# Score matmuls on 128 rows instead of 96, and a bias matmul on 128 rows instead of 64

## The chip, the cores and the metric

The kernel runs as one program on the 8 cores of one Trainium2 chip; each core takes 2 of the 16 graphs and no core talks to another. The metric is the device time of the slowest core in microseconds (us), lower is better. Before the change it is 348.82 us, the median of 3 runs (348.49 to 349.01).

## The reference, cut to what matters

```python
# x: (16, 512, 384), adj: (16, 512, 512); 12 heads of 32
# layer 0: masked attention over the graph, with residual and norm
q, k, v = heads(x @ Wq + bq), heads(x @ Wk + bk), heads(x @ Wv + bv)
scores = einsum('bhqd,bhkd->bhqk', q, k) / sqrt(32) + beta * adj
scores = where(adj > 0, scores, -9e15)
x = layernorm(x + softmax(scores) @ v)
# two graph layers on h = x, then residual and norm
for l in range(2):
    u_left, u_right = h @ (h @ W_left[l].T).T / temper, h @ (h @ W_right[l].T).T / temper
    u = u_left * triu(adj, 0) + u_right * triu(adj, 1).T
    e = exp(u) * adj
    h_lin = h @ W_lin[l].T + b_lin[l]
    h = relu(layer_norm((e / (e.sum(2) + 1e-10)) @ h_lin, ln_a[l], ln_b[l]))
x = layernorm(x + h)
```

## The kernel before

A core's attention is 6 groups (2 graphs by 3 groups of 4 heads) of 16 tiles: a tile is 128 queries against all 512 keys for one head. Operands are split into a high and a low part in fp32r, and most products are summed from three passes (high by high, high by low, low by high). For the scores the three passes lie under each other in the contraction: `q_stack` and `k_stack` hold three blocks of 32 rows for each head, so that one matmul of 96 rows and 512 columns gives a tile. Three pairs of stacks are used in turn. TensorE takes, for each tile in order, the score matmul, four transposes of the tile four places back, and a share of other work (projections, probabilities by v, and in graph 1 the first products of the graph layers). VectorE adds the mask and takes the row's extreme, ScalarE takes the exponential. After tile 96 come four slots (layer 0 for graphs 0 and 1, then layer 1 for graphs 0 and 1, k = 0 to 3); in the two slots of layer 1 each of the four value tiles is nine matmuls of 128 rows and one matmul that adds the bias over 64 rows, of which `pick_parts` has ones in rows 0 and 32 and zeros elsewhere.

Of the kernel before, what the change touches and what calls it, by code (L numbers as in the profile page):

```python
# [20 lines left out]
F32 = mybir.dt.float32  # L21
# [5 lines left out]
BATCH, N, D, H = 16, 512, 384, 12  # L27
NB = BATCH // CORES
P = 128
HD = D // H  # L30
NT = N // P
DC = D // P
HG = P // HD
# [30 lines left out]
def wait(eng, sem, value):  # L64

    if value > 0:
        eng.wait_ge(sem, value)


def gnn_kernel(nc, x, xT, adj, adjT, Wq, bq, Wk, bk, Wv, bv, beta, WT_left, WT_right, WT_lin, b_lin, ln_a, ln_b,  # L70
               ln_a0, ln_b0, out):
    with ExitStack() as ctx:
        build(nc, ctx, x, xT, adj, adjT, Wq, bq, Wk, bk, Wv, bv, beta, WT_left, WT_right, WT_lin, b_lin, ln_a, ln_b,
              ln_a0, ln_b0, out)


def build(nc, ctx, x, xT, adj, adjT, Wq, bq, Wk, bk, Wv, bv, beta, WT_left, WT_right, WT_lin, b_lin, ln_a, ln_b,
# [4 lines left out]
    def sem(name):  # L82
        return ctx.enter_context(nc.semaphore(name))
# [7 lines left out]
    def over(*generations):  # L91

        made = []
        most = max(sum(size(what[1]) for what in buffers) for buffers in generations)
        for buffers in generations[:-1]:
            with ExitStack() as freed:
                made.append([sb(*what, held=freed) for what in buffers])
        made.append([sb(*what) for what in generations[-1]])
        rest = most - sum(size(what[1]) for what in generations[-1])
        if rest:  # L100
            sb("rest_" + generations[0][0][0], [P, rest])
        return made
# [36 lines left out]
        [("m_right", [P, 2, DC, N], F32R)])  # L139
    (bias1, v1), (hT1,) = over([("bias1", [P, NT, N]), ("v1", [P, NT, D])], [("hT1", [P, 2, DC, N], F32R)])  # L140
    (att,), (z,) = over([("att", [P, NT, D])], [("z", [P, NT, D])])
    stack_shape = [3 * HD, HG, N]
    up_names = [[(f"up{u}_{t}", [P, N - t * P]) for t in range(NT)] for u in range(NB)]
    (qs0, ks0), (aT0, *up0), (e_part_last,) = over(
        [("q_stack0", stack_shape, F32R), ("k_stack0", stack_shape, F32R)],
# [11 lines left out]
    b_parts, pick_parts = new[9:]  # L157
# [5 lines left out]
    q_stack, k_stack = (qs0, qs1, qs2), (ks0, ks1, ks2)  # L163
# [18 lines left out]
    adj_first, adj_loaded = sem("adj_first"), [sem(f"adj_loaded{u}") for u in range(NB)]  # L182
    a_loaded = [sem(f"a_loaded{u}") for u in range(NB)]
    ident_ready, consts, masks_ready, ones_ready = sem("ident_ready"), sem("consts"), sem("masks_ready"), sem("ones_ready")

    wq_rest_hi, wq_rest_lo, wk_rest_hi, wk_rest_lo = (sem("wq_rest_hi"), sem("wq_rest_lo"), sem("wk_rest_hi"),
                                                      sem("wk_rest_lo"))
# [33 lines left out]
    r_shift, out_act, out_dve, out_stored = sem("r_shift"), sem("out_act"), sem("out_dve"), sem("out_stored")  # L221

    STACK_DMAS = 3 * HG * 16


    def at(group, t):
# [26 lines left out]
    def stacked_upto(stacked, G):  # L253


        if G < 0:
            return 0
        if stacked is q_stacked:
            return G * STACK_DMAS + 2 * HG * 16
        return G * STACK_DMAS - (HG * 16 if G else 0)  # L260

# [16 lines left out]
    def bank(k, r):  # L278

        if k == 0:  # L280
            return 1 if r < DC else 1 - (r - DC) % 2
        return (k * OUTS + r) % 2
# [16 lines left out]
    def layer(k):  # L299
        return k // NB  # L300

    def value_bank(k, n):
        return ps_last[n] if k == SLOTS - 1 else ps_p[bank(k, VAL + n)]
# [21 lines left out]
    def layer_weight(l, m):  # L325

        return weights[m], l * 3 + m + 1
# [101 lines left out]
    def _(pe):  # L429
# [19 lines left out]
        def attention_scores(T):  # L449
            G, t = divmod(T, SUBS)  # L450
            n, j = divmod(t, HG)
            if T < HG:
                if T == 0:
                    pe.wait_ge(q_stacked, stacked_upto(q_stacked, 0))
                pe.wait_ge(placed_act, HG + j + 1)
                pe.wait_ge(placed_dve, HG + j + 1)
            elif t == 0:
                pe.wait_ge(q_stacked, stacked_upto(q_stacked, G))
                pe.wait_ge(k_stacked, stacked_upto(k_stacked, G))
                if G == 1:  # L460
                    pe.wait_ge(placed_act, 3 * HG)
            wait(pe, masked, T - 2)
            if T == 2:
                pe.wait_ge(v_out, NT)
            nc.tensor.matmul(ps_s[T % 3][:, :], q_stack[G % 3][:, j, n * P:(n + 1) * P], k_stack[G % 3][:, j, :],  # L465
                             start=True, stop=True).then_inc(s_done, 1)
# [69 lines left out]
        def share(T):  # L536

            G, t = divmod(T, SUBS)
            for n, (_, tiles) in enumerate(PE_V):
                for part in range(3):  # L540
                    if tiles[part] == T:
                        part_of_v(n, part)
            for group, tiles in PE_Q.items():
                if T in tiles:
                    part_of_q(group, tiles.index(T))
            for group, tiles in PE_K.items():
                if T in tiles:
                    part_of_k(group, tiles.index(T))
            if T in PE_O:
                if G + 2 < GROUPS:  # L550
                    pe.wait_ge(q_lo, G + 3)
                if G == GROUPS - 1:
                    pe.wait_ge(p_lo, DC + 4)
                transpose_o(G - 1)
            if t in PE_PV[0]:
                times_v(G, 0, PE_PV[0].index(t))
            if t in PE_PV[1] and G:
                times_v(G - 1, 1, PE_PV[1].index(t))
# [54 lines left out]
        def value(k, n):  # L613
            r = VAL + n
            w, split = layer_weight(layer(k), 2)
            if n == 0:
                pe.wait_ge(wl_lo, split)
            if k == SLOTS - 1 and n >= 2:
                pe.wait_ge(c_read, k * NT)
            else:  # L620
                pe.wait_ge(p_lo, k * OUTS + r - 1)
            if k == 0 and n == 3:
                pe.wait_ge(normed, GROUPS)
            n_mm = 0
            for s, t in PASSES:
                for h in range(DC):
                    n_mm += 1
                    last = nc.tensor.matmul(value_bank(k, n)[:, 0:D], hT[k % 2][:, s, h, n * P:(n + 1) * P],  # L628
                                            w[:, t, h, :], start=(n_mm == 1), stop=(n_mm == 9 and layer(k) == 0))
            if layer(k):  # L630
                pe.wait_ge(b_lo, 1)
                last = nc.tensor.matmul(value_bank(k, n)[:, 0:D], pick_parts[0:2 * HD, :], b_parts[0:2 * HD, :],  # L632
                                        start=False, stop=True)
            last.then_inc(p_done, 1)

# [55 lines left out]
        for T in range(TILES):  # L691
            attention_scores(T)
            if T >= HG:
                transpose_p(T - HG)
            share(T)
            if T in PE_FEATURES0:
                features(0, PE_FEATURES0.index(T))
            for s, first in enumerate(PE_SIDES0):
                if first <= T < first + 3:
                    side(0, DC + s, T - first)  # L700

        transpose_p(TILES - 4)
        transpose_p(TILES - 3)
        value(0, 0)
        transpose_p(TILES - 2)
        transpose_p(TILES - 1)
        value(0, 1)
        for m in range(NT):
            times_v(GROUPS - 1, 1, m)
        value(0, 2)  # L710
        pe.wait_ge(p_lo, VAL + 2)
        transpose_o(GROUPS - 1)
# [605 lines left out]
    def _(pool):  # L1318
        def split_x(u, c):
            pool.wait_ge(x_hi, u * DC + c + 1)  # L1320
            nc.gpsimd.tensor_tensor(xs[:, 1, c, :], x_raw[:, c, :], xs[:, 0, c, :].bitcast(F32),
                                    ALU.subtract).then_inc(x_lo, 1)
# [67 lines left out]
        def inverse_std(u, i):  # L1390
# [10 lines left out]
            for n in tiles:  # L1401
# [2 lines left out]
            last.then_inc(r_shift, 1)  # L1404


        pool.memset(ident[:, :], 0.0).then_inc(ident_ready, 1)
        pool.wait_ge(ident_ready, 1)
        pool.affine_select(out=ident[:, :], in_=ident[:, :], compare_op=ALU.not_equal, fill=1.0, base=0,
                           pattern=[[-1, P]], channel_multiplier=1).then_inc(ident_ready, 1)  # L1410
        split_x(0, 2)
        pool.memset(tri_low[:, :], 1.0).then_inc(masks_ready, 1)
        pool.wait_ge(masks_ready, 1)
# [2 lines left out]
        pool.wait_ge(masks_ready, 2)  # L1416
        nc.gpsimd.tensor_scalar(tri_up[:, :], tri_low[:, :], -1.0, 1.0, ALU.mult, ALU.add)
        nc.gpsimd.tensor_copy(pick_low[:, :], tri_low[:, :]).then_inc(masks_ready, 1)
        pool.wait_ge(wk_rest_hi, 1)
        nc.gpsimd.tensor_tensor(w_k[:, 1, :, P:D], wk_stage[:, :, P:D], w_k[:, 0, :, P:D].bitcast(F32),  # L1420
                                ALU.subtract).then_inc(wk_rest_lo, 1)
# [79 lines left out]
```

## Time and profile before

| what | value |
|---|---|
| time, median of 3 | 348.82 us |
| span of the profiled execution (core 7, the slowest) | 345.7 us |
| spans of the 8 cores | 343.1 to 345.7 us |
| PE busy (matmuls) | 312.2 us, 90% |
| DVE busy | 244.1 us, 71% |
| ACT busy | 189.6 us, 55% |
| POOL busy | 128.0 us, 37% |
| granted TensorE clock, mean of core 7 | 0.983 |
| PE in 45 to 100 us / 100 to 170 us | busy 54.3 of 55 / 67.8 of 70 us |
| POOL: memset of `ident`, 128 x 128 | starts at 0.79 us, takes 0.20 us |
| POOL: memset of one column, 128 x 1 | takes 0.10 us |
| POOL: idle 1.5 to 8.78 us (waits for the high part of x), then 11.4 to 18.01 us (waits for the high part of Wk) | 7.25 and 6.63 us |
| PE: first score matmul / fourth tile | starts at 26.67 us / 32.43 us |

The share of a span says how long an engine had an instruction in it. Matmuls are pipelined: the next starts before the one in front has ended, so the distance between two starts tells more than a duration. The time of the run (348.82 us) is a little longer than the span from first to last instruction (345.7 us).

### The profile page before, as it was taken

How to read it: one execution, taken by the hardware profiler on the slowest of the kernel's cores; microseconds unless marked ns; L12 is line 12 of the kernel's file. 1: busy time of each engine (PE TensorE's matmuls, PEld its weight loads, DVE VectorE, ACT ScalarE, POOL GpSimd, SP SyncE). 2: the span in 40 equal slices, each digit the busy share in tenths (PEclk: the TensorE clock that was granted, in tenths of full speed). 3: DMA queues.
4: the chain of work that ended last, by engine and by line, in shares of the span. 5: the costliest groups of instructions: out<-in, count | busy, mean ns of one | idle time of the engine just before them, and what ended most of it. 6: DMA issues, size and time to landing. Idle time of an engine off the chain costs nothing.

```text
span 345.7 us, 5651 instructions; the slowest of 8 cores (343.1 to 345.7 us)
## 1 busy us (share of the span) xinstructions
PE 312.2 (90%) x1940; PEld 248.9 (72%) x1940; DVE 244.1 (71%) x574; ACT 189.6 (55%) x392; POOL 128.0 (37%) x133
## 2 busy tenths in 40 slices
PE   1679899999999989999999999998999999999950
PEld 0577657766776756576778969997798897988850
DVE  2695867687768898866756973677654585598786
ACT  4464998778778888787651444137411273123431
POOL 0267027970003430035040448833241032543555
PEclk9998999999999999999999999999999999999995
DMA  6970448496331238100009400200000000000022
GB/s 145 253 194 2 99 100 212 123 289 149 86 90 47 62 78 273 62 2 2 3 2 221 136 0 2 68 2 1 0 2 0 0 3 0 0 2 1 2 91 91
DMA packets 18140, 25.02 MB, mean 72 GB/s; under 512 B 3392, under 2 KB 11072, under 8 KB 18112
## 3 DMA queue, kind: packets, MB, share of 16 engines
q1 hardware_dynamic: 18112, 24.66, 27.2%
q8 instruction: 16, 0.26, 0.3%
q14 instruction: 12, 0.10, 0.1%
HBM read 14.95 MB, written 1.57 MB: 48 GB/s over the span
## 4 chain that ended last, share of the span: by engine, by line
PE 61%; DVE 19%; issue 6%; ACT 6%; DMA 2%; POOL 2%; SPq 1%; POOLq 0%; DVEq 0%
PE bank L603 12%; PE bank L472 10%; PE bank L672 7%; PE bank L465 6%; PE bank L488 6%; PE bank L437 6%; PE bank L628 6%; PE bank L444 4%; PE bank L654 3%; DVE e_row L1090 3%; DMA bias<-in_adj 2%; DVE sm L984 2%; ACT e_row L815 2%; DVE z L1153 1%; DVE e_row L1086 1%
## 5 line engine op out<-in xcount | busy, mean ns | idle before, releaser
L984 DVE CUSTOM_DVE_ANT_0 sm<-bank,bias 128x512 f32<-128x512 f32 x96 | 65.2, 683 | 28.6 <-PE bank L465 27.9
L770 ACT ACTIVATE sm<-sm,least 128x512 f32<-128x512 f32 x96 | 69.4, 723 | 22.8 <-DVE least L984 22.2
L472 PE MATMUL bank<-ident,sm 128*128 128x128 f32 x384 | 57.7, 273 | 3.5 <-DVE pT L993 2.7
L472 PEld LDWEIGHTS bank<-ident,sm 128*128 128x128 f32 x384 | 46.9, 140 | 15.2 <-issue 4.2
L465 PE MATMUL bank<-k_stack,q_stack 96*128 96x512 f32 x96 | 43.7, 455 | 2.9 <-issue 2.9
L437 PE MATMUL bank<-xs,weights 128*128 128x512 f32 x108 | 34.6, 447 | 7.2 <-ACT xs L747 7.2
L778 ACT COPY pT<-bank 128x512 f32<-128x512 f32 x48 | 27.8, 578 | 11.6 <-PE bank L472 11.2
L993 DVE COPY pT<-bank 128x512 f32<-128x512 f32 x48 | 32.9, 685 | 0.0
L603 PE MATMUL bank<-xs,weights 128*128 128x512 f32 x108 | 30.3, 411 | 1.7 <-DVE xs L1055 1.2
L1383 POOL TENSOR_TENSOR e_part<-e_row,e_part 128x512 fp32r<-128x512 f32 x12 | 16.5, 1372 | 40.2 <-ACT e_part L820 40.2
L465 PEld LDWEIGHTS bank<-k_stack,q_stack 96*128 96x128 f32 x96 | 18.2, 190 | 18.2 <-issue 9.8
L488 PE MATMUL bank<-pT,v 128*32 128x256 f32 x384 | 30.1, 390 | 0.2
L437 PEld LDWEIGHTS bank<-xs,weights 128*128 128x128 f32 x108 | 21.4, 212 | 11.8 <-ACT weights L824 4.9
L603 PE MATMUL bank<-hT,weights 128*128 128x512 f32 x108 | 26.0, 395 | 1.5 <-DVE m_left L1061 1.2
L1347 POOL TENSOR_TENSOR weights<-x_raw,weights 128x1152 fp32r<-128x1152 f32 x3 | 8.1, 2683 | 51.6 <-ACT weights L788 51.6
L672 PE MATMUL bank<-vals,e_part 128*128 128x386 f32 x144 | 25.9, 339 | 0.0
L672 PEld LDWEIGHTS bank<-vals,e_part 128*128 128x128 f32 x144 | 25.5, 189 | 0.2
L603 PEld LDWEIGHTS bank<-xs,weights 128*128 128x128 f32 x108 | 18.7, 188 | 9.4 <-issue 4.1
L603 PEld LDWEIGHTS bank<-hT,weights 128*128 128x128 f32 x108 | 19.9, 188 | 6.8 <-DVE m_left L1061 2.0
L815 ACT ACTIVATE e_row<-e_row 128x512 f32<-128x512 f32 x16 | 10.1, 631 | 25.3 <-DVE e_row L1090 25.3
L811 ACT CAST vals<-bank 128x384 fp32r<-128x384 f32 x12 | 5.8, 479 | 28.5 <-PE bank L632 14.8
L770 ACT ACTIVATION_READ_ACCUMULATOR sm<-sm,least 128x1 f32 x96 | 18.2, 189 | 0.0
(143 smaller groups left out, 578.2 us busy)
## 6 DMA issues: line engine op xcount, KB each, us to landing
q_stack<-q_hi_part SPq DMA_DIRECT2D x48, 64.0 KB, 3.9
k_stack<-k_hi_part SPq DMA_DIRECT2D x40, 64.0 KB, 2.0
aT<-in_adjT SPq DMA_DIRECT2D x2, 1024.0 KB, 8.6
x_raw<-in_xT SPq DMA_DIRECT2D x6, 256.0 KB, 9.5
y<-in_x SPq DMA_DIRECT2D x2, 768.0 KB, 8.8
q_stack<-q_lo_part SPq DMA_DIRECT2D x20, 64.0 KB, 2.2
bias<-in_adj SPq DMA_DIRECT2D x2, 512.0 KB, 10.4
bias<-in_adj SPq DMA_DIRECT2D x1, 1024.0 KB, 8.9
```

Of the source, the lines that this page charges most:

```text
L437: last = nc.tensor.matmul(to[:, :], w[:, s, h, c * P:(c + 1) * P], xs[:, t, h, :], start=(part == order[0] and h == 0), stop=(part == orde ...
L465: nc.tensor.matmul(ps_s[T % 3][:, :], q_stack[G % 3][:, j, n * P:(n + 1) * P], k_stack[G % 3][:, j, :], start=True, stop=True).then_inc(s_ ...
L472: last = nc.tensor.transpose(ps_t[T % 2][:, m * P:(m + 1) * P], sm[:, T % RING, m * P:(m + 1) * P], ident[:, :])
L488: last = nc.tensor.matmul(ps_o[j * HD:(j + 1) * HD, 2 * h * P:(2 * h + 2) * P].rearrange("p (a q) -> p a q", a=2), v_sb[group_graph(G)][:, ...
L603: last = nc.tensor.matmul(ps_p[bank(k, r)][:, :], w[:, s, h, c * P:(c + 1) * P], hT[k % 2][:, t, h, :], start=(part == 0 and h == 0), stop ...
L628: last = nc.tensor.matmul(value_bank(k, n)[:, 0:D], hT[k % 2][:, s, h, n * P:(n + 1) * P], w[:, t, h, :], start=(n_mm == 1), stop=(n_mm == ...
L672: last = nc.tensor.matmul(to[:, 0:HW], e_rows[:, s, t, n * P:(n + 1) * P], values[:, q, t, :], start=(n_mm == 1), stop=(n_mm == 3 * NT))
L770: nc.scalar.activation(tile, tile, ACT.Exp, bias=least[:, T % RING:T % RING + 1], scale=-1.0, accum_out=sums[G % 2][:, n, j:j + 1]).then_i ...
L778: nc.scalar.copy(pT[:, phase_buffer(T), j, :, :], ps_t[1][:, :].rearrange("p (m q) -> p m q", m=NT)).then_inc(pt_odd, 1)
L815: nc.scalar.activation(e_row[t % 3][:, :], e_row[t % 3][:, :], ACT.Exp, scale=1.0 / float(D) ** 0.5).then_inc(u_exp, 1)
L984: nc.vector.tensor_tensor_reduce(out=sm[:, T % RING, :], in0=ps_s[T % 3][:, :], in1=bias[u][:, t // HG, :], scale=1.0, scalar=BIG, op0=ALU ...
L993: nc.vector.tensor_copy(pT[:, phase_buffer(T), j, :, :], ps_t[0][:, :].rearrange("p (m q) -> p m q", m=NT)).then_inc(pt_even, 1)
```

## The change

The stacks get 128 partitions. GpSimd writes zeros once into rows 96 to 127 of all three pairs, the first pair before its split of x, the other two pairs after the masks. TensorE waits for them before the first tile of groups 0, 1 and 2. The score matmul then takes all 128 rows, as its slices take all rows of the stacks. The bias matmul takes all 128 rows of `pick_parts` and `b_parts`.

```diff
-    stack_shape = [3 * HD, HG, N]
+    stack_shape = [P, HG, N]
...
+    SPARE = slice(3 * HD, P)
...
         def attention_scores(T):
...
+            if t == 0 and G < 3:
+                pe.wait_ge(spare_zero, 2 * (G + 1))
...
-                last = nc.tensor.matmul(value_bank(k, n)[:, 0:D], pick_parts[0:2 * HD, :], b_parts[0:2 * HD, :],
+                last = nc.tensor.matmul(value_bank(k, n)[:, 0:D], pick_parts[:, :], b_parts[:, :],
                                         start=False, stop=True)
...
+        def zero_spare(s):
+
+            wait(pool, spare_zero, 2 * s)
+            nc.gpsimd.memset(q_stack[s][SPARE, :, :].bitcast(F32), 0.0).then_inc(spare_zero, 1)
+            pool.wait_ge(spare_zero, 2 * s + 1)
+            nc.gpsimd.memset(k_stack[s][SPARE, :, :].bitcast(F32), 0.0).then_inc(spare_zero, 1)
...
+        pool.wait_ge(ident_ready, 2)
+        zero_spare(0)
+        pool.wait_ge(spare_zero, 2)
         split_x(0, 2)
...
         nc.gpsimd.tensor_copy(pick_low[:, :], tri_low[:, :]).then_inc(masks_ready, 1)
+        pool.wait_ge(masks_ready, 3)
+        for s in range(1, 3):
+            zero_spare(s)
+        pool.wait_ge(spare_zero, 6)
         pool.wait_ge(wk_rest_hi, 1)
```

## Rows read from the trace of the kernel before

**Rows 1.** Groups by line and shape; busy us, mean ns of one, idle before.

```profile
L465 PE MATMUL bank<-k_stack,q_stack 96*128 96x512 f32 x96 | 43.7, 455 | 2.9 <-issue 2.9
L603 PE MATMUL bank<-hT,weights 128*128 128x512 f32 x108 | 26.0, 395 | 1.5 <-DVE m_left L1061 1.2
```

**Rows 2.** Timeline of PE in attention and in layer 1; start us, busy us.

```profile
101.54 0.39 PE L465 MATMUL bank<-k_stack,q_stack 96*128 96x512 f32 x1
...
265.67 0.44 PE L632 MATMUL bank<-b_parts,pick_parts 64*128 64x384 f32 x1
266.04 1.83 PE L628 MATMUL bank<-weights,xs 128*128 128x384 f32 x9
267.80 0.44 PE L632 MATMUL bank<-b_parts,pick_parts 64*128 64x384 f32 x1
```

**Rows 3.** Chain that ended last, near the end; start us, us, what.

```profile
321.08 0.63 ACT e_row L815
...
324.00 1.28 POOL e_part_last L1383
```

More of the change, by code:

```diff
@@ L184, in build @@
     ident_ready, consts, masks_ready, ones_ready = sem("ident_ready"), sem("consts"), sem("masks_ready"), sem("ones_ready")
+    spare_zero = sem("spare_zero")
     wq_rest_hi, wq_rest_lo, wk_rest_hi, wk_rest_lo = (sem("wq_rest_hi"), sem("wq_rest_lo"), sem("wk_rest_hi"),
```

## The prediction

> In attention TensorE has almost no idle time, so a cheaper score matmul would pay in full. I see nothing to save there. A 96-row score matmul behind a projection takes 0.39 us [rows 2], the same as the 395 ns mean of matmuls with 128 rows and 512 columns [rows 1]. The mean of 455 ns over all 96 [rows 1] is longer, but I put that down to the short transposes in front of most of them, which hide less of a weight load; rows do not change that. I expect 0 from the scores.
>
> The 64-row bias matmul is another case: from its start to the next one 0.37 us pass, while the nine 128-row matmuls of the same width behind it take 1.76 us, 0.196 us each [rows 2]. So each of the eight should get 0.17 us cheaper. The four of slot 2 lie on PE's chain: 4 x 0.17 = 0.7 us. The four of slot 3 run while the end is set by ACT's exponential and then GpSimd's last split [rows 3], so I count 0 to 0.2 us for them.
>
> Added are six memsets on GpSimd. From 0.10 us for one column and 0.20 us for 128 I estimate 1.8 us each. The first two fit into its 7.25 us of idle time, the other four (7.1 us) overrun a gap of 6.63 us by 0.5 us, and nothing on TensorE needs that result before about 32 us. Some slowing of VectorE beside them, at most a few tenths, may cost 0.1 us.
>
> Sum: -0.7 - 0.1 + 0.1 = -0.7 us, 348.1 us. The strongest way to the other side: the memsets take twice the estimate or slow VectorE's weight splits, so that the first score matmul starts over 1 us late and the time is 349.7 us. A smaller gain in the scores, if the 60 ns over the 395 were partly due to the rows, would pull further down, to 345 us at the most optimistic; I give it little weight.
>
> Likeliest 348.1 us, range 346.9 to 349.0 us; faster by over 0.2% 0.47, within 0.2% 0.43, slower by over 0.2% 0.10.

## The result and the profile after

The kernel after takes 351.15 us (median of 4 runs, 350.22 to 351.27) against 348.91 us for the kernel before (4 runs, 348.49 to 349.06). The ratio is 1.0067, with a 95% interval of 1.0037 to 1.0097: 2.3 us slower (1.3 to 3.4), where 0.7 us faster was forecast. Some executions of a kernel run 4 to 9% longer, with a lower granted clock on the cores of one die; the ratios and their intervals leave these out.

| what | before | after |
|---|---|---|
| span of the profiled execution, slowest core | 345.7 us | 349.4 us |
| last score matmul starts, median of 8 cores (lowest to highest) | 171.9 us (171.3 to 173.9) | 177.4 us (174.8 to 179.1) |
| first bias matmul to the end, core 1 | 82.2 us | 80.7 us |

The last two rows of the table have the story: about 5.5 us are lost before the attention ends, and about 1.5 us are won back after it. Each trace is one execution. In all executions whose cores are on record the time is 1.7 to 1.9 us above the slowest core's span, so by an estimate from that and the 345.7 us the traced execution of the kernel before took about 347.5 us, less than its median of 348.91. That would explain why the spans differ by 3.7 us and the medians by 2.2.

Where the loss begins is seen from what TensorE waited for. These are the waits of PE in the first 40 us on the slowest core (total us, times, longest), of the kernel before (core 7), then of the kernel after (core 5), where all lines moved by a few numbers (L444 became L446, L944 became L948):

```profile
PE bank L437 <- ACT xs L747: 7.2, 2, 4.9
PE bank L465 <- issue: 2.9, 1, 2.9
PE bank L444 <- DVE weights L944: 2.7, 1, 2.7
```

```profile
PE bank L446 <- DVE weights L948: 9.6, 1, 9.6
PE bank L439 <- ACT xs L751: 7.3, 3, 6.2
```

The wait for VectorE's low part of Wv (the weights of the values v) grew from 2.7 to 9.6 us. VectorE writes that part behind its first six mask instructions. Here are these in the kernel before (timeline of DVE; start us, us):

```profile
12.48 0.43 DVE L1041 TENSOR_SCALAR oT<-bias 128x512 f32<-128x512 f32 x1 [1.63 <-DMA bias<-in_adj]
12.94 0.48 DVE L1043 TENSOR_SCALAR bias<-bias,beta_neg 128x512 f32<-128x512 f32 x1
13.46 0.69 DVE L1046 TENSOR_TENSOR bias<-bias,oT 128x512 f32<-128x512 f32 x1
...
15.78 1.35 DVE L944 SCALAR_TENSOR_TENSOR weights<-pT,weights 128x1152 fp32r<-128x1152 f32 x1
```

and in the kernel after, first DVE, then POOL of the same core and stretch:

```profile
12.05 1.64 DVE L1045 TENSOR_SCALAR oT<-bias 128x512 f32<-128x512 f32 x1 [1.06 <-DMA bias<-in_adj]
13.72 1.99 DVE L1047 TENSOR_SCALAR bias<-bias,beta_neg 128x512 f32<-128x512 f32 x1
15.75 0.69 DVE L1050 TENSOR_TENSOR bias<-bias,oT 128x512 f32<-128x512 f32 x1
16.47 1.27 DVE L1045 TENSOR_SCALAR oT<-bias 128x512 f32<-128x512 f32 x1
17.77 1.99 DVE L1047 TENSOR_SCALAR bias<-bias,beta_neg 128x512 f32<-128x512 f32 x1
19.80 2.17 DVE L1050 TENSOR_TENSOR bias<-bias,oT 128x512 f32<-128x512 f32 x1
21.89 1.76 DVE L948 SCALAR_TENSOR_TENSOR weights<-pT,weights 128x1152 fp32r<-128x1152 f32 x1
```

```profile
11.60 1.80 POOL L1414 MEMSET q_stack<- 32x2048 f32 x1
13.46 1.97 POOL L1416 MEMSET k_stack<- 32x2048 f32 x1
15.49 1.97 POOL L1414 MEMSET q_stack<- 32x2048 f32 x1
17.51 1.97 POOL L1416 MEMSET k_stack<- 32x2048 f32 x1
19.57 1.85 POOL L1438 TENSOR_TENSOR weights<-att,weights 128x768 fp32r<-128x768 f32 x1
```

Lay the two over each other. The tensor_scalar that starts at 12.05 us ends at 13.69, 0.29 us after the memset that was running ended (13.40). The next starts at 13.72 and ends at 15.71, 0.28 us after the next memset (15.43). All four tensor_scalars end so, 0.28 or 0.29 us after a memset, and take 1.27 to 1.99 us instead of 0.43 and 0.48. The tensor_tensor at 15.75 us, with a memset running beside it, takes 0.69 us as before; the one at 19.80, beside a GpSimd instruction that reads SBUF, takes 2.17. The low part of Wv starts at 21.89 us instead of 15.78.

Five of the eight cores look like this: they wait 8.0 to 9.6 us and start the first score matmul at 31.0 to 32.6 us, where before the change all cores started it at 25.3 to 26.7 us. On cores 1, 3 and 7 the first two tensor_scalars ran ahead of the memsets and only the other two were held. There the wait is 3.5 to 3.8 us and the first score matmul starts at 25.6 to 27.4 us, but VectorE's eight casts of the stacks take 8.3 us (before the change 5.4 to 6.8 on the eight cores), and TensorE stands another 2.0 to 2.8 us for v before the third score matmul. Their last score matmul starts at 174.8 to 176.5 us, that of the other five at 177.2 to 179.1 us.

The gain is seen further on, in the value tiles of layer 1, in the timeline of PE of the kernel after; the rows of the kernel before are [rows 2]:

```profile
268.74 0.34 PE L636 MATMUL bank<-b_parts,pick_parts 128*128 128x384 f32 x1
268.91 1.72 PE L632 MATMUL bank<-weights,xs 128*128 128x384 f32 x9
270.47 0.34 PE L636 MATMUL bank<-b_parts,pick_parts 128*128 128x384 f32 x1
```

From one bias matmul to the next (ten matmuls) 1.73 us pass. In [rows 2] it was 2.13 us.

The score matmuls hardly changed; here are their groups in the kernel after (compare the first of [rows 1]: 455 ns):

```profile
L469 PE MATMUL bank<-k_stack,q_stack 128*128 128x512 f32 x96 | 43.0, 448 | 0.1
L469 PEld LDWEIGHTS bank<-k_stack,q_stack 128*128 128x128 f32 x96 | 18.0, 188 | 15.4 <-issue 7.5
```

### The profile page after: what moved, and what is told of

Read it like the earlier page. It is cut to its first block, busy times and chain, and to the rows that moved or that the text cites. A ratio compares the mean times of both kernels' runs of the same rounds, so it can differ in the third digit from the quotient of the medians.

```text
span 349.4 us, 5661 instructions; the slowest of 8 cores (345.0 to 349.4 us)
## 1 busy us (share of the span) xinstructions
PE 310.0 (89%) x1940; PEld 249.7 (71%) x1940; DVE 252.3 (72%) x574; ACT 188.8 (54%) x392; POOL 139.4 (40%) x139
## 3 DMA queue, kind: packets, MB, share of 16 engines
q1 hardware_dynamic: 18112, 24.66, 27.4%
## 4 chain that ended last, share of the span: by engine, by line
PE 57%; DVE 24%; ACT 7%; issue 6%; DMA 2%; POOL 2%; SPq 1%; POOLq 0%; DVEq 0%; ACTq 0%
PE bank L607 11%; PE bank L476 10%; PE bank L676 7%; PE bank L492 7%; PE bank L469 6%; PE bank L632 5%; PE bank L439 5%; PE bank L658 3%; DVE e_row L1094 3%; DMA bias<-in_adj 2%; PE bank L446 2%; DVE sm L988 2%; ACT e_row L819 2%; ACT sm L774 1%; DVE z L1157 1%
## 5 line engine op out<-in xcount | busy, mean ns | idle before, releaser
L469 PE MATMUL bank<-k_stack,q_stack 128*128 128x512 f32 x96 | 43.0, 448 | 0.1
L439 PE MATMUL bank<-xs,weights 128*128 128x512 f32 x108 | 33.1, 431 | 7.3 <-ACT xs L751 7.3
L607 PE MATMUL bank<-xs,weights 128*128 128x512 f32 x108 | 30.4, 412 | 1.7 <-DVE xs L1059 1.1
L469 PEld LDWEIGHTS bank<-k_stack,q_stack 128*128 128x128 f32 x96 | 18.0, 188 | 15.4 <-issue 7.5
L439 PEld LDWEIGHTS bank<-xs,weights 128*128 128x128 f32 x108 | 20.2, 201 | 11.3 <-issue 6.1
L446 PE MATMUL bank<-weights,xs 128*128 128x384 f32 x72 | 17.7, 392 | 9.6 <-DVE weights L948 9.6
L607 PEld LDWEIGHTS bank<-xs,weights 128*128 128x128 f32 x108 | 18.7, 188 | 9.4 <-issue 4.1
L819 ACT ACTIVATE e_row<-e_row 128x512 f32<-128x512 f32 x16 | 10.1, 631 | 25.3 <-DVE e_row L1094 25.3
L446 PEld LDWEIGHTS bank<-weights,xs 128*128 128x128 f32 x72 | 14.5, 222 | 10.1 <-issue 10.0
```

The source lines that it names most:

```text
L439: last = nc.tensor.matmul(to[:, :], w[:, s, h, c * P:(c + 1) * P], xs[:, t, h, :], start=(part == order[0] and h == 0), stop=(part == orde ...
L446: last = nc.tensor.matmul(v_bank(u, n)[:, 0:D], xs[:, s, h, n * P:(n + 1) * P], w_v[:, t, h, :], start=(part == 0 and h == 0), stop=(part ...
L607: last = nc.tensor.matmul(ps_p[bank(k, r)][:, :], w[:, s, h, c * P:(c + 1) * P], hT[k % 2][:, t, h, :], start=(part == 0 and h == 0), stop ...
```

## The experiments

### The bias matmuls alone

The kernel before, with this one edit:

```diff
-                last = nc.tensor.matmul(value_bank(k, n)[:, 0:D], pick_parts[0:2 * HD, :], b_parts[0:2 * HD, :],
+                last = nc.tensor.matmul(value_bank(k, n)[:, 0:D], pick_parts[:, :], b_parts[:, :],
```

> The kernel before with the eight bias matmuls of layer 1 on 128 rows, nothing else. Between the two traces the way from the first bias matmul to the last shrank from about 60.4 to 57.6 us, of which 1.4 us would be the matmuls themselves (8 x 0.175). My theory, that the 64-row shape alone kept the weight loads from being pulled ahead and that all eight lie on the way to the end, expects 347.4 us (1.5 us faster). The theory of the prediction, in which the four of the last slot are hidden behind ACT and GpSimd, expects 348.2 us. A rival in which the shape is not the cause and the later part only recovered lost time expects 348.9 us, no change.

Measured: ratio 0.9922 (0.9897 to 0.9948) to the kernel before, which took 348.86 us on the same chip, so 2.7 us faster (1.8 to 3.6). The timeline of PE, slot 2:

```profile
264.07 0.33 PE L632 MATMUL bank<-b_parts,pick_parts 128*128 128x384 f32 x1
264.25 1.72 PE L628 MATMUL bank<-weights,xs 128*128 128x384 f32 x9
265.81 0.33 PE L632 MATMUL bank<-b_parts,pick_parts 128*128 128x384 f32 x1
```

The weight loads of TensorE show why. First the kernel before (64 rows), then this one:

```profile
265.66 0.18 PEld L632 LDWEIGHTS bank<-b_parts,pick_parts 64*128 64x128 f32 x1 [0.25 <-issue]
266.04 1.51 PEld L628 LDWEIGHTS bank<-weights,xs 128*128 128x128 f32 x9 [0.19 <-issue]
```

```profile
265.63 0.19 PEld L632 LDWEIGHTS bank<-b_parts,pick_parts 128*128 128x128 f32 x1
265.81 1.57 PEld L628 LDWEIGHTS bank<-weights,xs 128*128 128x128 f32 x9
```

With 64 rows the load starts together with its matmul (265.66 and 265.67), after a pause, and the next load starts only at 266.04, after another pause, together with the first of the nine. With 128 rows the load starts 0.18 us ahead of its matmul and there is no pause. Each value tile gets 0.39 us shorter (2.13 to 1.74 us; 0.40 in the kernel after), not the 0.175 that my expectation used.

The four tiles of slot 3 got shorter too (first to last bias matmul 57.5 us instead of 60.4 on core 1), but that led nowhere. From the first bias matmul to the end core 1 went from 82.2 to 80.6 us, which is the 1.6 us of slot 2 alone. In the chain of waits of this kernel (core 7) the end of slot 3 is still made of the same steps, each 0.94 us ahead of [rows 3] (1.6 us gained in slot 2, less the 0.6 us by which this core entered the slot later than before):

```profile
320.14 0.63 ACT e_row L815
...
323.06 1.28 POOL e_part_last L1383
```

and PE now waits for the split value tiles, four times and 1.9 us in all, where it waited 0.2 us before:

```profile
322.85 0.80 PE L672 MATMUL bank<-vals_last,e_part_last 128*128 128x386 f32 x3 [0.25 <-DVE vals_last L1067]
324.00 7.67 PE L672 MATMUL bank<-vals_last,e_part_last 128*128 128x386 f32 x42 [0.36 <-DVE vals_last L1067]
```

So the cause named in the expectation held, its size and its reach did not. The traces account for 1.6 us; what the time moved beyond that (at least 0.2 us, about 1 us by the middle of the interval) they do not. More on this stands under what stays open.

### The zeros alone

The kernel after, with the operands cut back:

```diff
-            nc.tensor.matmul(ps_s[T % 3][:, :], q_stack[G % 3][:, j, n * P:(n + 1) * P], k_stack[G % 3][:, j, :],
+            nc.tensor.matmul(ps_s[T % 3][:, :], q_stack[G % 3][0:3 * HD, j, n * P:(n + 1) * P], k_stack[G % 3][0:3 * HD, j, :],
...
-                last = nc.tensor.matmul(value_bank(k, n)[:, 0:D], pick_parts[:, :], b_parts[:, :],
+                last = nc.tensor.matmul(value_bank(k, n)[:, 0:D], pick_parts[0:2 * HD, :], b_parts[0:2 * HD, :],
```

> The kernel after with the score matmuls back on 96 rows and the bias matmuls back on 64; the six memsets and TensorE's waits for them stay. If the memsets cost the time and the scores cost nothing, it takes what the kernel after takes plus what the bias matmuls gave: 352.6 us. If the 128-row score matmuls themselves cost time (more rows, a lower clock, another start of the weight load), it is faster than the kernel after plus 1.4 us: 349 to 350 us.

Measured: 353.23 us, ratio 1.0126 (1.0078 to 1.0173), 4.4 us slower than before (2.7 to 6.0). TensorE's wait is that of the kernel after (waits of PE, first 40 us, core 3, the slowest):

```profile
PE bank L446 <- DVE weights L948: 9.3, 1, 9.3
```

Here all eight cores wait, 8.1 to 9.7 us. All of the loss is there with the score matmuls on 96 rows, close to the 352.6 us expected of the memsets. Nor is it TensorE's own wait for the zeros: the last memset of the kernel after ends at 19.48 us on core 5, and no wait for one stands in the list. It is the memsets, through VectorE. 4.4 less 2.7 gives 1.7 us, and the whole change measured 2.3: within the intervals the two parts add up.

### The zeros of stacks 1 and 2 later

```diff
-        pool.wait_ge(masks_ready, 3)
-        for s in range(1, 3):
-            zero_spare(s)
-        pool.wait_ge(spare_zero, 6)
         pool.wait_ge(wk_rest_hi, 1)
...
         build_bias(0, range(2, NT))
+        pool.wait_ge(bias_step[0], 3 * 2)
+        for s in range(1, 3):
+            zero_spare(s)
+        pool.wait_ge(spare_zero, 6)
```

> The kernel after with the four memsets of stacks 1 and 2 moved behind GpSimd's first mask tiles (about 32 us), where GpSimd is idle for about 16 us, TensorE needs the rows only at tiles 16 and 32, and VectorE works on PSUM inputs. If their place next to VectorE's first mask work is the whole cost and 128 rows cost and give nothing in the scores: 347.4 us, the same as with the bias matmuls alone, with VectorE's two tensor_scalar forms back at 0.43 and 0.49 us. If 128 rows cost time in the scores: 349 us or more. If they give time there: below 346.8 us.

Measured: ratio 0.9936 (0.9904 to 0.9967), 2.2 us faster than before (1.2 to 3.3). VectorE's first two mask instructions, then the moved memsets on POOL of the same core (3):

```profile
11.93 0.43 DVE L1045 TENSOR_SCALAR oT<-bias 128x512 f32<-128x512 f32 x1 [0.80 <-DMA bias<-in_adj]
12.39 0.49 DVE L1047 TENSOR_SCALAR bias<-bias,beta_neg 128x512 f32<-128x512 f32 x1
```

```profile
32.65 1.81 POOL L1414 MEMSET q_stack<- 32x2048 f32 x1
34.52 1.80 POOL L1416 MEMSET k_stack<- 32x2048 f32 x1
```

The same four memsets, about 21 us later, cost nothing that shows: last score matmul at 172.4 us (median of cores), against 171.9 before. This kernel has 128-row score matmuls, the one with the bias matmuls alone has 96-row ones. Their ratios, 0.9936 and 0.9922, can't be told apart. (0.9936 makes 346.6 us, just under the 346.8 that was to mean a gain of the scores; but the kernel with the bias matmuls alone came out at 346.1, so that bound was set too high.) Nor can the stretches of attention be told apart. Here is a little over one tile of attention with 96 rows (the kernel with the bias matmuls alone), then with 128 (this kernel):

```profile
59.84 0.50 PE L465 MATMUL bank<-k_stack,q_stack 96*128 96x512 f32 x1
60.18 0.60 PE L472 MATMUL bank<-ident,sm 128*128 128x128 f32 x4
60.71 0.64 PE L488 MATMUL bank<-pT,v 128*32 128x256 f32 x8
61.28 0.51 PE L465 MATMUL bank<-k_stack,q_stack 96*128 96x512 f32 x1
```

```profile
60.22 0.51 PE L469 MATMUL bank<-k_stack,q_stack 128*128 128x512 f32 x1
60.56 0.60 PE L476 MATMUL bank<-ident,sm 128*128 128x128 f32 x4
61.10 0.64 PE L492 MATMUL bank<-pT,v 128*32 128x256 f32 x8
61.67 0.51 PE L469 MATMUL bank<-k_stack,q_stack 128*128 128x512 f32 x1
```

A tile takes 1.44 us in the one and 1.45 in the other. The starts within it lie 0.34, 0.53 and 0.57 us apart with 96 rows, and 0.34, 0.54 and 0.57 with 128.

### Each memset in four pieces

```diff
-            nc.gpsimd.memset(q_stack[s][SPARE, :, :].bitcast(F32), 0.0).then_inc(spare_zero, 1)
+            for j in range(HG):
+                last = nc.gpsimd.memset(q_stack[s][SPARE, j, :].bitcast(F32), 0.0)
+            last.then_inc(spare_zero, 1)
```

and the same for `k_stack`; the places stay those of the kernel after.

> The kernel after with each memset of 2048 columns split into four of 512 columns, in the same places, so that GpSimd is busy at least as long in total. Theory one: a running memset shuts out VectorE's SBUF to SBUF tensor_scalar until that memset has ended. Then a wait is at most one short memset (about 0.5 us) instead of 1.8, the four slow instructions of 1.3 to 2.0 us fall to 1.0 us or less, and the time to 348.5 to 349.5 us. Theory two: the cost comes from GpSimd being late with its own next work (low split of Wk, mask tiles). Then nothing changes: 351.1 us or a little more.

Measured: ratio 0.9948 (0.9928 to 0.9968), 1.8 us faster than before (1.1 to 2.5). Timeline of DVE, then of POOL, on core 1:

```profile
11.13 0.56 DVE L1045 TENSOR_SCALAR oT<-bias 128x512 f32<-128x512 f32 x1
11.72 0.49 DVE L1047 TENSOR_SCALAR bias<-bias,beta_neg 128x512 f32<-128x512 f32 x1
12.24 0.69 DVE L1050 TENSOR_TENSOR bias<-bias,oT 128x512 f32<-128x512 f32 x1
12.97 0.45 DVE L1045 TENSOR_SCALAR oT<-bias 128x512 f32<-128x512 f32 x1
13.46 0.71 DVE L1047 TENSOR_SCALAR bias<-bias,beta_neg 128x512 f32<-128x512 f32 x1
14.21 0.69 DVE L1050 TENSOR_TENSOR bias<-bias,oT 128x512 f32<-128x512 f32 x1
```

```profile
11.89 2.75 POOL L1415 MEMSET q_stack<- 32x512 f32 x4
14.69 1.92 POOL L1419 MEMSET k_stack<- 32x512 f32 x4
16.67 2.76 POOL L1415 MEMSET q_stack<- 32x512 f32 x4
```

GpSimd is busy from 11.9 us on without a gap, for longer than before the split (2.75 us for what took 1.8 to 2.1), and starts its next work no sooner (22.25 us on this core, 20.02 there in the kernel after). Yet the tensor_scalars take 0.45 to 0.71 us here, and 0.45 to 0.83 on all eight cores. This rules out a late GpSimd as the main cause and leaves an exclusive hold by one instruction: what a tensor_scalar waits for is the memset that is running, and a short one takes 0.52 us when nothing is in its way. The recovery was larger than expected (347.1 us, not 348.5 to 349.5). A small part of the loss may remain: the eight casts of the stacks take 6.1 to 7.6 us here (before the change 5.4 to 6.8), and the last score matmul starts at 173.7 us (median of cores), against 172.4 with the memsets moved.

## Why the prediction was wrong

The main cause of the measured 2.3 us: four GpSimd memsets of 32 x 2048 that ran while VectorE built its first masks. Each shut out VectorE's SBUF to SBUF tensor_scalar until it had ended. On the slowest core VectorE started the low part of Wv (the weights of the values v) 6.1 us later, and TensorE stood 9.6 us for it instead of 2.7. Four more cores waited 8.0 to 9.0 us. The other three waited 3.5 to 3.8 us for it and another 2.0 to 2.8 us for v, behind slower casts of VectorE. With the six memsets added and all matmuls as before, the kernel was 4.4 us slower (2.7 to 6.0). With four of the memsets moved about 21 us back, and all the rest of the change, it was 2.2 us faster (1.2 to 3.3). With each memset in its place but cut in four short ones, it was 1.8 us faster (1.1 to 2.5).

**The score matmuls would give nothing: right.** The prediction read the 60 ns between the score mean of 455 ns and the 395 ns of other matmuls of 512 columns as a matter of what runs in front, not of the rows. On 128 rows the mean is 448 ns, and a tile in attention takes 1.44 us on 96 rows and 1.45 on 128. On 96 and on 128 rows alike a score matmul is shown with 0.39 or 0.40 us behind a projection and about 0.48 behind transposes.

**The bias matmuls would get 0.17 us cheaper each: right in kind, too small by more than half.** Measured: 0.40 us for each value tile (nine matmuls and the bias matmul: 2.13 to 1.73 us from one bias matmul to the next), 0.20 from the bias matmul itself (0.37 to 0.17 us) and 0.20 from the nine behind it. With the bias matmuls alone changed, the kernel was 2.7 us faster (1.8 to 3.6). The prediction compared those 0.37 us with 0.196 us for one of the nine behind. It missed that the nine had a loss of their own: 1.76 us between two 64-row matmuls, where the same nine take 1.56 us between two 128-row ones. A change of shape costs on both sides, when the engine goes into the 64-row matmul and when it leaves it, and the yardstick of 0.196 us had one of these costs in it. The Trainium skill, in "TensorEngine Tiling (Array Packing)", section "Key Properties", says that changing the tiling mode drains TensorE; its section "Available Configurations" has 64 rows by 128 columns as another configuration than 128 by 128. The weight loads agree with it: with the 64-row matmul they paused 0.25 us before its load and 0.19 us behind, with the 128-row one not at all. Score matmuls on 96 rows show no such cost, as the 1.44 and 1.45 us of a tile say.

**Only four of the eight bias matmuls would count, those of layer 1 of graph 0 (slot 2): right.** From the first bias matmul to the end the way shrank by 1.5 to 1.6 us, which is 4 x 0.40. The other four (graph 1, slot 3) run while ACT's exponential and GpSimd's last split set the end. With the bias matmuls alone changed, TensorE waits 1.9 us there for VectorE's split of the value tiles, instead of 0.2.

**The six memsets would take 1.8 us each and cost 0.1 us at VectorE: the step that failed.** The duration was right (1.80 us). What followed was worked out only on GpSimd's own queue: an overrun of its idle gap by 0.5 us that nobody needs. (Four times 1.8 us is 7.2, which makes it 0.6; in the trace GpSimd's next instruction started 1.6 us later, at 19.57 instead of 18.01 us.) The slowing of VectorE was put at a few tenths, without a row for it, and it was 6.1 us on the path of the slowest core (the low part of Wv started at 21.89 us instead of 15.78). The four tensor_scalars took 6.9 us together instead of about 1.8, a tensor_tensor that met GpSimd's split of Wk took 2.17 us instead of 0.69, and the four casts of the k stack behind them got slower as well (3.5 to 3.9 us on the eight cores, before the change 2.1 to 3.7). The prediction's way to the other side named this, as "slow VectorE's weight splits", with over 1 us and 349.7 us; but all slower outcomes together got a chance of one in ten, and the range ended at 349.0.

What could have been read ahead: the rows of VectorE from 12.5 to 15.8 us lie in the gap in which GpSimd stood idle (11.4 to 18.01 us), and VectorE's work there is on TensorE's path, as TensorE's wait of 2.7 us for the low part of Wv shows. The Trainium skill states the rule in "SBUF — State Buffer", section "SBUF: two separate sides": VectorE and GpSimd share a pair of ports, which goes as an exclusive lock to whichever starts first, for the whole instruction. It counts among the users VectorE instructions in a two-port mode, and those with two SBUF inputs only against a GpSimd instruction that reads SBUF. The trace agrees: the tensor_scalars ended 0.28 and 0.29 us after the memset; a tensor_tensor with two SBUF inputs took its 0.69 us beside a memset, whose row shows no input, and 2.17 us beside a split, which reads SBUF. (The mode of an instruction is in no row.) And the memsets cut in four gave nearly all of the time back.

What stays open: with the bias matmuls alone the time fell by 2.7 us (1.8 to 3.6), of which the traces show 1.6. The spans of the cores split the rest. Over 19 executions before and 9 with that change, the average core became 2.0 us faster (344.9 to 343.0) and the slowest of the eight 2.6 us (347.1 to 344.6). So some 0.4 us are on every core, and some 0.6 us come from the slowest core lying less far behind the others. Why is not shown. An earlier start of attention is not it in the one trace: the first score matmul started at 23.5 to 27.2 us, but the last one at 170.5 to 174.5 (median 172.6), where it was 171.9 before. Whether 128 rows in the scores move the time by a few tenths of a us can't be told from these intervals.

## What to carry to other kernels

A gap in an engine's row is not free room if its neighbour works in it: before work is put on GpSimd, look at what VectorE does in the same microseconds, and if it is SBUF to SBUF work on the path, move the new work to a stretch where VectorE reads PSUM, or cut it into short instructions; both worked here. A matmul of 64 rows among matmuls of 128 rows cost 0.40 us here, more than the 0.17 us to the next start that it takes on 128 rows, so pad it with zeros where these cost nothing; 96 rows needed no padding here. When the price of one odd instruction is read from a timeline, take the whole period around it, as its neighbours bear a part of it.

## What the runs showed of the hardware

A GpSimd memset of 32 x 2048 f32 took 1.80 us alone and one of 32 x 512 0.52 us; with VectorE's turns in between the same 2048 columns in four pieces took up to 2.93 us. In the profile such waits look like work: a tensor_scalar of 0.48 us is shown as busy for 1.99, and VectorE's busy time on the slowest core rose from 244.1 to 252.3 us for the same 574 instructions. TensorE's long wait had a further effect: the granted clock in the stretch from 20 to 30 us was 0.55 in the kernel after, at its lower level of 1.2 GHz for most of it, and 0.83 before. After 9.59 us of idle time the 36 matmuls for the values took 8.94 us, where after 2.72 us of idle time before the change they took 6.51. On core 3 of the kernel after they took 6.51 us after 3.50 us of idle time, on cores 1 and 7 8.07 and 8.05 us after 3.66 and 3.85.
